# Who issues the 4 KB transfer of the negated row maxima: SyncE in its order, or ScalarE behind its own copy

## Chip, cores and metric

One Trainium2 chip, 8 cores, one program on all of them. Each pair of cores works on one of the four sequences, and the two cores of a pair each produce half of the 256 output columns. The metric is the device time in microseconds (us) of the slowest core, the median of the runs. No data pass between cores.

## What is computed

The reference is a two-layer gated decoder block on x (4 sequences, 512 tokens, 256 columns) with a context of the same shape. Cut to what matters here, each layer begins with 16-head cross attention:

```
q, k, v = layernorm(x) @ Wq + bq, ctx @ Wk + bk, ctx @ Wv + bv      # 16 heads of 16 columns
scores  = q k^T / sqrt(16)   (+ bias[h, row - column] in layer 0)
x       = x + tanh(gate) * softmax(scores) v   (then @ Wo + bo in layer 1)
```

Layer 0 then has a feed-forward block with a sine in it, layer 1 a mixture of 16 experts with soft dispatch. Everything is float32 in the reference; the kernel gets near it by splitting numbers into high and low halves of bfloat16 or float16.

## The kernel before, in words

The program is written per engine, by hand. Each engine has one list of instructions that it follows in order, and semaphores tie the lists together. There are four stages: attention of layer 0, feed-forward, attention of layer 1, experts. The change touches only the two attention stages (`attention_layer`, called with layer 0 and 1; `biased` is true in layer 0).

**Stacks.** Queries and keys of one head lie as 96 rows ("stacks", `KROWS`: three bfloat16 parts of 16 columns in six combinations) by 512 tokens in the tiles `qs` and `ks`. The first four heads are spread on TensorE (line 256); the others go out to memory and come back through SyncE's queue (L196 stores the parts, L208 loads stacks).

**Two passes over a head.** The softmax needs the row maximum before the exponent is taken, and the scores are wanted transposed. So TensorE makes the scores of head d twice. In `maxima(d, g)` (L545) it makes them with the query on the partitions, two tiles of 512 columns at a time, "step" 2d+g; VectorE adds the bias from a slab (`slabh`, layer 0 only) and reduces to the row maximum (L793 in layer 0, L798 in layer 1). In `scores(d, kt)` (L560, and L565, L567 with the bias) it makes them transposed, 4 tiles for each head, with two extra rows of `qs` (rows 96 and 97, `KROWS:KALL`) that hold 8 minus the row maximum as a high and a low part. ScalarE then takes exp (L696), VectorE or GpSimd makes the low half (L818, L971), and TensorE multiplies with the values (L586, L588), six score tiles later.

**The negated maxima.** For a pair p of heads (2p, 2p+1): VectorE negates and splits them (L804 to L811), TensorE turns them into 16 partitions by 128 (`turn_neg`, L594), ScalarE copies them from PSUM into the tile `negT` (`copy_neg`, L708), and a DMA of 4 KB brings them into the two rows of `qs`. This DMA is `store_neg` (L466) on SyncE before. There are 8 for each layer, 16 in all. `scores` of the pair waits for it (L555):

```
if kt == 0 and d % 2 == 0:
    pe.wait_ge(neg_in[d // 2 % 2], (layer * PAIRS // 2 + d // 4 + 1) * 16)
```

**Order of the work.** The loop over c = 0..15 on each engine is the steady state: TensorE makes scores of head c, the maxima steps of head c+4 (steps 8 and 9 in c = 0 belong to head 4; step 12 is the first of c = 2 and belongs to head 6), and the products of the tiles six places back. At the end of an even c comes `turn_neg(c/2 + 1)`, and ScalarE has `copy_neg(c/2 + 1)` at the same place. Pair 0 comes ahead of the loop, pair 1 at the end of c = 0, and pair 1 is wanted at the start of c = 2. A bank of maxima may be written again once VectorE has taken the step two before it.

**SyncE's order in layer 0.** All DMAs of the kernel are issued by SyncE (SP), each behind the ones ahead of it: constants, x, weights; slabs 0 to 3; parts and stacks of the near heads, slabs 4 and 5; then parts of keys 8 to 15, `store_neg(0)`, parts of queries 8 to 15, the four stack loads, and in the loop:

```
if c and c - 1 + NSLAB < H:
    sp.wait_ge(scores_made, c * NT)
    load_slab(c - 1 + NSLAB)
```

Six slab buffers are used in turn, so slab 6 is the first that waits for a buffer; it is 320 KB (`slabh`) and 160 KB (`slabl`). At c = 0 the loop loads `vectors` (640 KB, L527) and then does `store_neg(1)`; slab 6 follows at c = 1, slab 7 at c = 2. VectorE waits for slab d ahead of the first maxima step of head d (L784).

Of the kernel before, what the change touches and what calls it, by code (L numbers as in the profile page):

```python
# [52 lines left out]
KROWS = TERMS * DH  # L53
KALL = KROWS + 2
# [302 lines left out]
def attention_layer(k, a, layer):  # L357
# [6 lines left out]
    max0, tile0, pair0, head0 = layer * 2 * H, layer * TILES, layer * PAIRS, layer * H  # L364
# [3 lines left out]
    neg_cut, neg_turned, neg_copied, neg_in = k.neg_cut, k.neg_turned, k.neg_copied, k.neg_in  # L368
# [23 lines left out]
    def raw_piece(i):  # L392
        size = KC * F // WP
        return raw[:, i % WP * size:(i % WP + 1) * size]

    def raw_weight(i):
        w, n = divmod(i, WP)
        size = KC * F // WP
        whole = a["L0_ffn_W1"].rearrange("p c f -> p (c f)") if w == 0 else a["L0_ffn_W2"].rearrange("p f d -> p (f d)")
        return whole[:, n * size:(n + 1) * size]  # L400
# [8 lines left out]
    def negates(c):  # L409

        return c % 2 == 0 and c + 2 < H
# [5 lines left out]
    with ExitStack() as local:  # L417
        def sb(n, shape, dt=F32):
            return local.enter_context(nc.sbuf_tensor(f"a{layer}_{n}", shape, dt))
# [9 lines left out]
        negT = sb("negT", [4 * NT, 2, P], BF16)  # L429
# [23 lines left out]
        with nc.Block() as block:  # L453
            @block.sync
            def _(sp):
                def load_slab(d):

                    for dst, dram in ((slabh, k.exth_dram), (slabl, k.extl_dram)):
                        row = dram.ap()[d:d + 1, :]
                        sp.dma_start(dst[:, d % NSLAB, 0:SLAB_USED], bass.AP(dram, row.offset, [[1, P], [1, SLAB_USED]]))\  # L460
                            .then_inc(slab_in[d % NSLAB], 16)

                def store_neg(p):

                    sp.wait_ge(neg_copied, pair0 + p + 1)
                    sp.dma_start(k.qs[KROWS:KALL, 2 * p:2 * p + 2, :], negT[:, p % 2, :]).then_inc(neg_in[p % 2], 16)  # L466

                def store_parts(u):
                    for n in range(3):
                        pr.sp_part(sp, layer, u, n)  # L470

                def load_stacks(u, others):
                    pr.sp_stacks(sp, layer, u, others)

                if biased:
                    sp.dma_start(k.const[:, :], a["const"]).then_inc(const_in, 16)
                    for i in range(2):
                        sp.dma_start(k.x[:, 2 * i:2 * i + 2, :], a["x"][:, 2 * i:2 * i + 2, :]).then_inc(x_in[i], 16)
                    sp.dma_start(k.ctxT[:, :, :], a["ctxT"]).then_inc(ctx_in, 16)
                    for n in (KEY, QUERY, 2):  # L480
                        sp.dma_start(k.wt[0][:, n], a["L0_w"][:, n]).then_inc(w0_in[n], 16)

                    sp.wait_ge(ext_cut, 3)
                    wide = lambda t: t.ap().rearrange("h (b n) -> (h b) n", n=P)
                    sp.dma_start(wide(k.exth_dram), exth[:, :].bitcast(F32)).then_inc(ext_stored, 16)
                    sp.dma_start(wide(k.extl_dram), extl[:, :]).then_inc(ext_stored, 16)
                    sp.wait_ge(ext_stored, 32)
                    for d in range(4):
                        load_slab(d)
                    store_parts(0)  # L490
                    load_stacks(0, 1)
                    load_slab(4)
                    store_parts(KC)
                    load_stacks(KC, 1)
                    load_slab(5)
                    store_parts(1)
                    store_neg(0)
                    store_parts(KC + 1)
                    for u in (1, KC + 1):
                        for n in range(2):  # L500
                            load_stacks(u, n)
                else:
                    store_parts(1)
                    for n in range(2):
                        load_stacks(1, n)
                    store_parts(KC)
                    load_stacks(KC, 1)
                    store_neg(0)
                    store_parts(KC + 1)
                    for n in range(2):  # L510
                        load_stacks(KC + 1, n)
                for c in range(H):
                    if biased:
# [4 lines that stand above are left out]
                        if c in W_AT:  # L518
                            i = W_AT.index(c)
                            if i >= WP:  # L520
                                sp.wait_ge(k.w_low, i - WP + 1)
                            sp.dma_start(raw_piece(i), raw_weight(i)).then_inc(k.w_in[i % WP], 16)
                        if c == 2:
                            sp.dma_start(mu[:, :, :], a["L1_ffn_mu"]).then_inc(mu_in, 16)
                            sp.dma_start(k.bv[0:1, :], a["bv"]).then_inc(k.bv_in, 16)
                        if c == 0:
                            sp.dma_start(k.vectors[:, :, :].rearrange("p n d -> p (n d)"),  # L527
                                         a["vectors"].to_broadcast([P, VECTORS * D])).then_inc(k.vectors_in, 16)
                        if 0 <= c - W1_AT < 4:
                            sp.dma_start(k.wt[1][:, c - W1_AT], a["L1_w"][:, c - W1_AT]).then_inc(k.w1_in, 16)  # L530
                    if negates(c):
                        store_neg(c // 2 + 1)

            @block.tensor
            def _(pe):
                def maxima(d, g):
# [150 lines left out]
            def _(act):  # L687
# [16 lines left out]
                def copy_neg(p):  # L704
                    act.wait_ge(neg_turned, pair0 + p + 1)
                    if p >= 2:
                        act.wait_ge(neg_in[p % 2], (layer * PAIRS // 2 + p // 2) * 16)
                    act.activation(negT[:, p % 2, :], turn_bank(p), ACT.Copy).then_inc(neg_copied, 1)  # L708

                def weight_high(i):  # L710

                    act.wait_ge(k.w_in[i % WP], (i // WP + 1) * 16)
                    act.activation(k.weight_piece(i)[0], raw_piece(i), ACT.Copy).then_inc(k.w_high, 1)
# [35 lines left out]
                if biased:  # L749
                    copy_neg(0)  # L750
                for t in range(2):
                    pr.act_values(act, layer, t, v_bank(t))
                if not biased:
                    copy_neg(0)
# [4 lines left out]
                for c in range(H + 2):  # L759
                    for kt in range(NT):  # L760
                        if c < H:
                            exp(c, kt)
                        if kt == 2 and c >= 2:
                            take_out(c - 2)
                    if biased and c in CUT_AT:
                        weight_high(CUT_AT.index(c))
                    if negates(c):
                        copy_neg(c // 2 + 1)
                    if biased and c == 2:
                        act.wait_ge(k.vectors_in, 16)  # L770
                        for n, gate in ((4, 0), (0, 1), (1, 2)):
                            act.activation(k.vectors[:, n, :], k.vectors[:, n, :], ACT.Copy,
                                           scale=k.gate[:, gate:gate + 1]).then_inc(k.bias_gated, 1)
# [688 lines left out]
def flamingo_kernel(nc, a, out):  # L1462
    with ExitStack() as ctx:
# [73 lines left out]
        k.sel_flat[KEY] = k.combine.out[:, :, :].rearrange("p t d -> p (t d)")[:, 0:3 * NEAR * KROWS // 2]  # L1537
        k.sel = [flat.bitcast(BF16).rearrange("p (n h d t) -> p n h d t", n=3, h=NEAR, d=DH) for flat in k.sel_flat]
        attention_layer(k, a, 0)
        ffn_layer(k, a)  # L1540
        attention_layer(k, a, 1)
        expert_layer(k, a, out)

# [64 lines left out]
```

## Time and profile before

| | us |
|---|---|
| median of 3 runs | 338.77 (338.54 to 340.67) |
| the profiled execution | 336.6 |
| its span (slowest core, core 5) | 334.7 |
| PE / DVE / ACT / POOL busy | 258.5 / 245.7 / 158.5 / 151.6 |
| the other cores' spans | 319.6 to 331.5 |

Between the profiled execution's time and its span lie 1.9 us. PE is TensorE, PEld its weight loads, DVE VectorE, ACT ScalarE, POOL GpSimd, SPq the issuing queue of SyncE. A row of the timeline has start, duration, engine, line, operation, tiles, and in brackets how long the engine sat idle before it and what released it. A row of DMA issues has the tile, the issuer, the count, the size and the time from issue to landing. Attention of layer 0 ends near 148 us, attention of layer 1 runs from 186 to near 285 us.

### The profile page before, as it was taken

How to read it: one execution, taken by the hardware profiler on the slowest of the kernel's cores; microseconds unless marked ns; L12 is line 12 of the kernel's file. 1: busy time of each engine (PE TensorE's matmuls, PEld its weight loads, DVE VectorE, ACT ScalarE, POOL GpSimd, SP SyncE). 2: the span in 40 equal slices, each digit the busy share in tenths (PEclk: the TensorE clock that was granted, in tenths of full speed). 3: DMA queues.
4: the chain of work that ended last, by engine and by line, in shares of the span. 5: the costliest groups of instructions: out<-in, count | busy, mean ns of one | idle time of the engine just before them, and what ended most of it. 6: DMA issues, size and time to landing. Idle time of an engine off the chain costs nothing. (4 is left out here: it accounts for less than half of the span.)

```text
span 334.7 us, 5395 instructions; the slowest of 8 cores (319.6 to 334.7 us)
## 1 busy us (share of the span) xinstructions
PE 258.5 (77%) x1960; PEld 152.7 (46%) x1960; DVE 245.7 (73%) x504; ACT 158.5 (47%) x322; POOL 151.6 (45%) x159
## 2 busy tenths in 40 slices
PE   4398619599859948879858596998677878799895
PEld 1143404255425525637746343424333445556685
DVE  2947527669998995866999627399999999584212
ACT  3356224267625744646853235256554659324410
POOL 5803232449983993208344611067775787100000
PEclk9969978789987996999999879559977877999978
DMA  7695497926561601004200351600000000230000
GB/s 185 121 159 153 101 270 166 305 56 169 147 162 30 181 37 35 2 1 139 51 0 0 100 135 49 184 5 3 1 2 0 2 0 2 68 140 2 0 0 32
DMA packets 19525, 26.76 MB, mean 80 GB/s; under 512 B 1957, under 2 KB 14506, under 8 KB 19370
## 3 DMA queue, kind: packets, MB, share of 16 engines
q1 hardware_dynamic: 19498, 26.41, 30.5%
q8 instruction: 15, 0.25, 0.3%
q14 instruction: 12, 0.10, 0.1%
HBM read 20.87 MB, written 5.47 MB: 79 GB/s over the span
## 5 line engine op out<-in xcount | busy, mean ns | idle before, releaser
L696 ACT ACTIVATE prob<-a_sb 128x512 f32<-128x512 f32 x128 | 74.5, 596 | 69.9 <-PE a_sb L567 45.3
L971 POOL TENSOR_TENSOR remn<-prob 128x512 f16<-128x512 f32 x68 | 78.4, 1168 | 53.0 <-ACT prob L696 52.7
L560 PE MATMUL a_sb<-qs,ks 98*128 98x512 bf16 x128 | 56.5, 443 | 12.6 <-DMA qs<-a_negT 11.4
L545 PE MATMUL a_mb<-ks,qs 96*128 96x512 bf16 x128 | 45.8, 449 | 18.2 <-DVE a_mx L798 8.6
L818 DVE TENSOR_TENSOR remn<-prob 128x512 f16<-128x512 f32 x60 | 55.4, 940 | 4.0 <-ACT prob L696 3.9
L586 PE MATMUL a_ob<-v,prob 128*128 128x49 bf16 x512 | 46.1, 192 | 6.5 <-DVE remn L818 6.5
L793 DVE CUSTOM_DVE_ANT_0 a_mb<-a_mb,a_slabh 128x512 f32<-128x512 f32 x64 | 42.7, 711 | 7.6 <-issue 4.8
L586 PEld LDWEIGHTS a_ob<-v,prob 128*128 128x128 bf16 x512 | 39.1, 102 | 14.5 <-DVE remn L818 7.6
L588 PE MATMUL a_ob<-v,remn 128*128 128x33 bf16 x512 | 43.7, 183 | 0.0
L588 PEld LDWEIGHTS a_ob<-v,remn 128*128 128x128 f16 x512 | 34.9, 101 | 16.4 <-issue 7.3
L798 DVE TENSOR_REDUCE a_mx<-a_mb 128x2 f32<-128x1024 f32 x32 | 38.5, 1214 | 1.8 <-PE a_mb L545 1.7
L565 PE MATMUL a_sb<-a_slabh,anti 128*128 128x256 f32 (+1 forms) x64 | 39.0, 610 | 0.0
L545 PEld LDWEIGHTS a_mb<-ks,qs 96*128 96x128 bf16 x128 | 11.7, 107 | 33.4 <-DVE a_mx L798 14.5
L567 PE MATMUL a_sb<-a_slabl,antih 128*128 128x256 f16 (+1 forms) x64 | 24.6, 384 | 0.0
L173 POOL TENSOR_TENSOR prob<-prob,part 128x512 f32<-128x512 f32 x5 | 5.8, 1155 | 39.8 <-ACT part L167 34.4
L560 PEld LDWEIGHTS a_sb<-qs,ks 98*128 98x128 bf16 x128 | 13.3, 104 | 18.1 <-issue 9.9
L1051 PE MATMUL ff_yb<-w2p,ff_hidp 128*128 128x256 f32 x96 | 13.0, 286 | 6.5 <-POOL ff_hidp L1166 5.3
L1166 POOL TENSOR_TENSOR ff_hidp<-remn,ff_hidp 128x512 fp32r<-128x512 f32 x8 | 10.5, 1319 | 11.5 <-DVE remn L1135 11.5
L1051 PEld LDWEIGHTS ff_yb<-w2p,ff_hidp 128*128 128x128 f32 x96 | 11.8, 188 | 8.0 <-POOL ff_hidp L1166 6.3
L307 POOL TENSOR_TENSOR v<-remn,v 128x256 bf16<-128x256 f32 x8 | 5.1, 668 | 22.7 <-ACT v L303 22.7
L157 PE MATMUL a_sb<-a_work,wt 128*128 128x512 f32 x16 | 11.6, 876 | 4.2 <-ACT a_work L732 3.4
L567 PEld LDWEIGHTS a_sb<-a_slabl,antih 128*128 128x128 f16 x64 | 6.7, 105 | 16.4 <-issue 14.5
(227 smaller groups left out, 467.4 us busy)
## 6 DMA issues: line engine op xcount, KB each, us to landing
a_slabh<-bias_high SPq DMA_DIRECT2D x16, 320.0 KB, 4.9
a_slabl<-bias_low SPq DMA_DIRECT2D x16, 160.0 KB, 5.8
a_work<-in_L_ffn_W SPq DMA_DIRECT2D x8, 256.0 KB, 5.0
wt<-in_L_w SPq DMA_DIRECT2D x7, 256.0 KB, 5.1
key_stacks<-part SPq DMA_DIRECT2D x3, 384.0 KB, 2.5
ks<-key_stacks SPq DMA_DIRECT2D x2, 576.0 KB, 6.8
qs<-query_stacks SPq DMA_DIRECT2D x2, 576.0 KB, 7.7
qs<-in_L_ffn_w SPq DMA_DIRECT2D x1, 1024.0 KB
```

What stands on the lines that cost most here:

```text
L545: mm = pe.matmul(mbank[step % 2][:, m, :], k.qs[0:KROWS, d, t * P:t * P + P], k.ks[0:KROWS, d, :], start=True, stop=True)
L560: mm = pe.matmul(sbank[n % 2][:, :], k.ks[0:KALL, d, kt * P:kt * P + P], k.qs[0:KALL, d, :], start=True, stop=True)
L565: pe.matmul(sbank[n % 2][:, 0:cols], k.anti[:, :], slabh[:, d % NSLAB, x0:x0 + cols].bitcast(F32R), start=False, stop=True, skip_group_che ...
L567: mm = pe.matmul(sbank[n % 2][:, 0:cols], k.antih[:, :], slabl[:, d % NSLAB, x0:x0 + cols], start=False, stop=True, skip_group_check=True)
L586: pe.matmul(obank[buf][:, qt * 64:qt * 64 + VW], hi(buf, kt, qt), k.v[:, kt, d, :], start=kt == 0 and qt == 0, stop=False, skip_group_chec ...
L588: mm = pe.matmul(obank[buf][:, qt * 64:qt * 64 + VLO], remn[:, buf, kt, qt * P:qt * P + P], k.v[:, kt, d, 0:VLO], start=False, stop=kt == ...
L696: act.activation(prob[:, d % 2, kt, :], sbank[n % 2][:, :], ACT.Exp).then_inc(exp_done, 1)
L793: ins = dve.tensor_tensor_reduce(out=mbank[step % 2][:, m, :], in0=mbank[step % 2][:, m, :], in1=back, scale=1.0, scalar=LOWEST, op0=ALU.a ...
L798: dve.tensor_reduce(mx[:, p % 2, d % 2, 2 * g:2 * g + 2], mbank[step % 2][:, :, :], AX.X, ALU.max)\
L818: dve.tensor_tensor(remn[:, d % 2, kt, :], prob[:, d % 2, kt, :], high[:, d % 2, kt, 1::2], ALU.subtract).then_inc(lo_dve, 1)
L971: pool.tensor_tensor(remn[:, c % 2, kt, :], prob[:, c % 2, kt, :], high[:, c % 2, kt, 1::2], ALU.subtract).then_inc(lo_pool, 1)
L1051: last = pe.matmul(y_of(j), hidp[:, hp, u % HR, j * P:j * P + P], k.w2p[:, wp, u, :], start=u == 0 and n == 0 and j % 2 == 0, stop=u == FT ...
```

## The change

`store_neg` is removed from SyncE's list, in all places; its DMA, with the same wait, now stands in ScalarE's list directly behind the copy that fills `negT`. Nothing else changes.

```
--- before.py
+++ after.py
-                def store_neg(p):
-                    sp.wait_ge(neg_copied, pair0 + p + 1)
-                    sp.dma_start(k.qs[KROWS:KALL, 2 * p:2 * p + 2, :], negT[:, p % 2, :]).then_inc(neg_in[p % 2], 16)
...
                     store_parts(1)
-                    store_neg(0)
                     store_parts(KC + 1)
...
                     load_stacks(KC, 1)
-                    store_neg(0)
                     store_parts(KC + 1)
...
-                    if negates(c):
-                        store_neg(c // 2 + 1)
...
                     act.activation(negT[:, p % 2, :], turn_bank(p), ACT.Copy).then_inc(neg_copied, 1)
+                    act.wait_ge(neg_copied, pair0 + p + 1)
+                    act.dma_start(k.qs[KROWS:KALL, 2 * p:2 * p + 2, :], negT[:, p % 2, :]).then_inc(neg_in[p % 2], 16)
```

SyncE before, layer 0, from the parts of the far keys to slab 7 (L196 and L208 parts and stacks, L466 the negated maxima, L460 the slabs, L522 a weight piece):

```order
L196 DMA key_stacks<-part 128x3x512
L196 DMA key_stacks<-part 128x2x512
L196 DMA key_stacks<-part 128x512
L466 DMA qs<-a_negT 2x8x128
L196 DMA query_stacks<-part 128x3x512
...
L208 DMA qs<-query_stacks 96x6x512
L527 DMA vectors<-in_vectors 128x1280
L466 DMA qs<-a_negT 2x8x128
L460 DMA a_slabh<-bias_high 128x640
L460 DMA a_slabl<-bias_low 128x640
L522 DMA a_work<-in_L_ffn_W 128x512
```

The same place of SyncE after the change:

```order
L196 DMA key_stacks<-part 128x3x512
L196 DMA key_stacks<-part 128x2x512
L196 DMA key_stacks<-part 128x512
L196 DMA query_stacks<-part 128x3x512
...
L208 DMA qs<-query_stacks 96x6x512
L520 DMA vectors<-in_vectors 128x1280
L460 DMA a_slabh<-bias_high 128x640
L460 DMA a_slabl<-bias_low 128x640
L515 DMA a_work<-in_L_ffn_W 128x512
```

Both transfers of the negated maxima are gone from here; the order of all other transfers is as it was, and slab 6 follows `vectors` directly.

ScalarE before, layer 0, from the copy of pair 0 through the value tiles to pair 1 and the heads behind it:

```order
L708 ACTIVATE a_negT<-a_sb 16x128
L293 ACTIVATE remn<-a_sb 128x256
...
L303 ACTIVATE v<-remn 128x16x16 x4
L696 ACTIVATE prob<-a_sb 128x512 x4
L708 ACTIVATE a_negT<-a_ob 16x128
L696 ACTIVATE prob<-a_sb 128x512 x7
```

The same place of ScalarE after:

```order
L698 ACTIVATE a_negT<-a_sb 16x128
L700 DMA qs<-a_negT 2x8x128
L293 ACTIVATE remn<-a_sb 128x256
...
L303 ACTIVATE v<-remn 128x16x16 x4
L686 ACTIVATE prob<-a_sb 128x512 x4
L698 ACTIVATE a_negT<-a_ob 16x128
L700 DMA qs<-a_negT 2x8x128
L686 ACTIVATE prob<-a_sb 128x512 x7
```

The DMA stands between the copy and the next exp (or, for pair 0, the next value tile). Line numbers behind the removed lines are 8 or 10 lower than before.

## Rows read from the trace of the kernel before

**Rows 1.** Spans and granted clock of cores: core, span, mean clock.
```profile
core 1: 331.5 us, clock 0.887
...
core 5: 334.7 us, clock 0.878
```

**Rows 2.** Waits of core 5: who waited for what, us, times, longest.
```profile
PE a_sb L560 <- DMA qs<-a_negT: 11.4, 2, 7.5
```

**Rows 3.** Timeline of core 5, layer 0, ahead of the first scores.
```profile
35.11 0.27 ACT L708 ACTIVATE a_negT<-a_sb 16x128 bf16<-16x128 bf16 x1 [0.81 <-PE a_sb L594]
...
39.40 0.33 SPq L208 DMA_DIRECT2D qs<-query_stacks  x1
...
42.85 0.41 ACT L294 ACTIVATE v<-a_sb 128x256 bf16<-128x256 f32 x1
...
43.09 0.83 SPq L466 DMA_DIRECT2D qs<-a_negT  x1
...
49.95 0.59 PE L560 MATMUL a_sb<-qs,ks 98*128 98x512 bf16 x1 [7.52 <-DMA qs<-a_negT]
```

**Rows 4.** DMA issues of core 5, 39.3 to 40.7 us.
```profile
qs<-query_stacks SPq DMA_DIRECT2D x1, 384.0 KB, 5.5
```

**Rows 5.** Timeline of core 5, layer 0, c = 0 to c = 2.
```profile
53.41 0.51 SPq L527 DMA_DIRECT2D vectors<-in_vectors  x1
...
56.13 0.65 SPq L466 DMA_DIRECT2D qs<-a_negT  x1
...
57.32 0.43 SPq L460 DMA_DIRECT2D a_slabl<-bias_low  x1
...
64.03 0.61 PE L560 MATMUL a_sb<-qs,ks 98*128 98x512 bf16 x1 [3.90 <-DMA qs<-a_negT]
...
65.99 0.69 DVE L793 CUSTOM_DVE_ANT_0 a_mb<-a_mb,a_slabh 128x512 f32<-128x512 f32 x1 [2.81 <-DMA a_slabl<-bias_low]
```

**Rows 6.** DMA issues of core 5, 49.5 to 53.9 us.
```profile
vectors<-in_vectors SPq DMA_DIRECT2D x1, 640.0 KB, 10.4
```

**Rows 7.** DMA issues of core 5, 56.7 to 57.7 us.
```profile
a_slabl<-bias_low SPq DMA_DIRECT2D x1, 160.0 KB, 7.8
```

**Rows 8.** Windows of core 5: PE, PEld, DVE, ACT, POOL, clock, DMA share, GB/s.
```profile
64.00:66.00 2.00, 1.97 (x12) 1.06 (x13) 0.01 (x1) 0.60 (x1) 0.00 (x0) 0.50 1.00 366
```

**Rows 9.** Timeline of core 5, VectorE, first instruction of steps 12 and 15.
```profile
66.01 0.06 DVE L787 MEMSET a_tick<- 128x1 f32 x1
...
74.78 0.06 DVE L787 MEMSET a_tick<- 128x1 f32 x1
```

**Rows 10.** Timeline of core 7, VectorE, the same two steps.
```profile
56.64 0.06 DVE L787 MEMSET a_tick<- 128x1 f32 x1 [1.81 <-DMA a_slabl<-bias_low]
...
63.07 0.06 DVE L787 MEMSET a_tick<- 128x1 f32 x1
```

**Rows 11.** Timeline of core 1, VectorE at both steps, SyncE at slab 7.
```profile
63.44 0.06 DVE L787 MEMSET a_tick<- 128x1 f32 x1 [1.69 <-DMA a_slabl<-bias_low]
...
71.47 0.06 DVE L787 MEMSET a_tick<- 128x1 f32 x1
...
59.34 1.13 SPq L460 DMA_DIRECT2D a_slabl<-bias_low  x1
```

**Rows 12.** DMA issues of core 1, 58.5 to 60.4 us.
```profile
a_slabl<-bias_low SPq DMA_DIRECT2D x1, 160.0 KB, 9.7
```

**Rows 13.** The issue on SyncE, core 5: duration in ns, least, median, most.
```profile
L466 SPq DMA_DIRECT2D qs<-a_negT x16: 610/619/826, 43.1 to 276.6; - x16
```

**Rows 14.** Timeline of core 5, ScalarE behind a copy, layer 0 and layer 1.
```profile
81.85 0.60 ACT L696 ACTIVATE prob<-a_sb 128x512 f32<-128x512 f32 x1 [0.37 <-PE a_sb L567]
...
276.64 1.74 ACT L696 ACTIVATE prob<-a_sb 128x512 f32<-128x512 f32 x3
```

**Rows 15.** Windows of core 5, the loop of layer 1.
```profile
217.00:285.00 68.00, 53.71 (x596) 28.16 (x597) 66.94 (x80) 41.82 (x90) 47.55 (x44) 0.80 0.02 4
```

**Rows 16.** Timeline of core 5, first scores of layer 1.
```profile
217.11 0.61 PE L560 MATMUL a_sb<-qs,ks 98*128 98x512 bf16 x1 [0.35 <-ACT v L294]
```

## The prediction

> **What bounds the kernel now.** I read the spans of the cores first, then the waits, then the timeline around the waits, and last the DMA issues there. The profiled execution took 336.6 us on core 5, whose span is 334.7; core 1 follows with 331.5 [rows 1]. The median of the runs is 338.77, 0.6% above the profiled one; I work out the sum on the profiled execution and take the difference in us from the median.
>
> The waits show what the change is about: TensorE's scores of core 5 sat idle 11.4 us for the transfer of the negated maxima, in two waits, the longest 7.5 [rows 2]. The timeline shows the first. ScalarE had copied pair 0 at 35.11 + 0.27 = 35.4, but SyncE issued the transfer only at 43.09, since its list had the slab and stack transfers ahead; the first scores began at 49.95 [rows 3]. So the 4 KB took up to 6.9 us from its issue. The other wait is that of pair 1 at c = 2: issued 56.13, scores at 64.03 [rows 5]. `vectors`, 640 KB, issued at 53.41, landed 10.4 us later, at 63.8 [rows 5, 6]: the small transfer came out just behind the large one ahead of it on the same issuer. Slab 6 stands behind both: issued at 57.32, landed 7.8 us later, at 65.12 [rows 5, 7]. In the window 64 to 66 the DMA share is 1.00 [rows 8]: the transfers are then limited by moving bytes, not by their issue.
>
> The reader is to see one more thing. VectorE waits for slab 6 too: its step 12 began at 65.99, after 2.81 us idle [rows 5]. The same wait is there on core 7 (step 12 at 56.64, 1.81 idle) and core 1 (63.44, 1.69 idle) [rows 10, 11]. In the loop of layer 1 VectorE is busy 66.94 of 68 us [rows 15]. So VectorE sets the pace, and the point from which it does so in layer 0 is set by a 480 KB slab, and not by the 4 KB.
>
> **The change part by part.** *Pair 0, layer 0.* ScalarE would issue at about 35.5 instead of 43.09. Even with the 6.9 us that this transfer took in the crowded queue [rows 3] it lands at 42.4. The next thing the first scores need is the last value tile, taken at 42.85 + 0.41 = 43.3 [rows 3]. They begin at about 43.5: 49.95 - 43.5 = 6.4 us earlier for TensorE. The maxima of head 4, a few matmuls on, need the near query stacks, issued 39.40, landed 5.5 later, at 44.9 [rows 3, 4], which costs about 1 of these.
>
> *Pair 1, layer 0.* Its copy moves forward with the rest, so it is issued near 56.13 - 6.4 = 49.7. Scores of c = 2, which TensorE was ready for at 64.03 - 3.90 = 60.1 [rows 5], would be reached near 53.7 and without a wait, if the transfer needs no more than 4 us.
>
> *What is late next.* Now slab 6. Behind the change it follows `vectors` directly, and is issued some 3 us earlier, but `vectors` is issued when its stack loads are, and these wait for stores that were themselves in the backlog. The bytes ahead of slab 6 are the same but for 8 KB. I keep its landing at 65.1; VectorE's step 12 begins then and not at 65.99: 0.87 us on core 5. On core 1 the same term is about 0.1, as step 12 already began with the landing [rows 11]. TensorE runs ahead by at most two maxima steps and then waits in c = 3. So of 6.4 + 3.9 = 10.3 us taken from before TensorE's c = 2, only 0.87 reaches VectorE by itself.
>
> *Catching up.* From step 12 to step 15 core 5 needed 74.78 - 66.01 = 8.77 us [rows 9], since TensorE had only begun c = 2 and had the lower clock, 0.50, that is 1.2 GHz, after its idle stretch [rows 8]. Core 7, with a shorter wait, needed 63.07 - 56.64 = 6.43 [rows 10]. The difference is 2.34. With the change TensorE, ScalarE and GpSimd have done their part of c = 2 while VectorE waits, so up to 2.34 could come back; but TensorE idles longer before the slab and will again be at the lower clock for the steps behind. The bounds are 0 and 2.34; I take the middle, 1.2.
>
> *ScalarE's cost.* No DMA is issued by ScalarE in this trace, so the cost is bounded by SyncE's: 610 to 826 ns for each issue [rows 13], with perhaps 0.1 for the wait on its own copy. I take 0.7, for 16 issues. They hold back the exp behind. Pair 0 has nothing behind it: ScalarE is idle until the next value tile, in both layers. In the loops the exp behind a copy starts 0.7 later; in layer 0 ScalarE had 0.37 us idle before the exp after that [rows 14], the shortest such gap, and two score banks and VectorE's own backlog lie behind it. I cost these at nothing. If that cover is gone, each costs 0.7 - 0.37 = 0.33. Only in the tail of layer 1, after the last copy, three exps follow without a gap [rows 14] and VectorE lives off them: 0.4 there, bounds 0 and 0.9.
>
> *Layer 1 otherwise.* First scores were released by a value tile, after 0.35 us [rows 16], not by the transfer: nothing to gain. SyncE has nothing urgent there.
>
> *The sum.* -0.87 - 1.2 + 0.4 = -1.7 us on core 5. 338.77 - 1.7 = 337.1.
>
> One rule of the Trainium skill bears on this. The row shows 4 KB that came out behind 640 KB of the same issuer [rows 5, 6]. The page "DMA: Bandwidth & Descriptors", section "Queues, rings and completion order", states that SyncE and ScalarE have separate rings on the same 16 DMA engines, served in turn packet by packet; by that rule pair 1 overtakes the backlog. Its section "Issuing engines are not separate DMA queues" states that issuing from several engines saves only the issue time. By the second the 4 KB would share the bytes' time with the backlog and win nothing but the issue, and rival C's time would be the likely one; by the first the sum above holds. No row of this trace can tell them apart, as all transfers are SyncE's.
>
> **The rivals.**
> A. *The early start is kept.* If slab 6 lands earlier too, because it is issued 3 us earlier and SyncE has no wait ahead of it, VectorE starts step 12 with TensorE's gain. For it: in both waits of [rows 2] the transfer was last. Against it: the DMA share of 1.00 [rows 8], and the landing in order behind `vectors`. It would give 338.77 - 6.4 + 0.4 = 332.8.
> B. *ScalarE becomes the one that holds the others.* The mechanism is its list behind each of the 14 copies in the loops: no exp can start while the DMA is issued. If exp is what VectorE lives off in the loop, as in the tail, an issue of 0.83 with 0.1 for the wait costs 0.93 - 0.37 = 0.56, times 14 is 7.8, less the gain of 2.1 without the tail term: 344.5. It decides from the point where hold minus gap (0.37) exceeds 2.1 / 14 = 0.15, a hold of 0.52 on each. For it: the hold is above that. Against it: VectorE busy 66.94 of 68 [rows 15], with work of its own queued.
> C. *The change doesn't do what it says for pair 1.* ScalarE's transfer waits in the same backlog. Issued near 50, it lies behind the stack loads but ahead of `vectors` (53.41), so it lands before 63.8. TensorE then reaches c = 2 late but before the slab; step 12 is unmoved, the catching up is lost: 338.77 - 0.87 + 0.4 = 338.3.
> D. *Nothing comes of it.* The slowest core is one like core 1, where step 12 already began at the landing (0.1 to gain) and slab 7, issued at 59.34, lands 9.7 later, at 69.0 [rows 11, 12], so that step 14 begins there at best and step 15 one step of 6.43 / 3 = 2.1 us later [rows 10], at 71.2 instead of 71.47. That leaves 0.3, and the tail takes it back: 338.77 - 0.3 + 0.4 = 338.9.
>
> **How the numbers follow.** Forecast 0.45, A 0.13, B 0.08, C 0.10, D 0.24. A measurement of this kernel can tell about 1% from no change, 3.4 us: below 335.4 is faster, above 342.2 slower. All of A and 0.05 of the forecast (all 2.34 back, no tail cost, and the slowest core better placed) are faster: 0.18. B alone is slower, a part of it by less than 1%: 0.06. The rest, 0.76, is within 1%. The range goes to 334.0, past the forecast's own lower end (338.77 - 0.87 - 2.34 = 335.6) and halfway to A, and to 339.8, which takes in D with a tail of 0.9 and the beginning of B.
>
> **What would show it.** Right: the first scores of core 5 in layer 0 near 43.5 with no wait for the transfer; scores of c = 2 without one; VectorE idle for 5 us or more until slab 6 at about 65; ScalarE's DMA rows 0.6 to 0.8 us long; gaps in exp of layer 1 not longer. Wrong: slab 6 landing several us earlier (A); VectorE's busy share in layer 1 falling with waits for exp (B); scores of c = 2 still released by the transfer (C); steps 12 to 15 as slow as before on the slowest core (D).

## The result and the profile after

The changed kernel took 340.08 us (median of 20 runs, 336.29 to 348.71), the kernel before on the same chip 337.10 (20 runs, 332.22 to 345.81). The ratio is 1.0123, with an interval of 1.0073 to 1.0173: the change makes the kernel 1.2% slower, where 0.5% faster was forecast. All ratios here compare undisturbed runs alone, so they need not go with the medians, and a kernel with a single such run has none. Two further comparisons gave 1.0009 and 1.0059 (below), so the size is less sure than the interval says.

The profiled execution took 340.28 us. The first view is the spans and granted clocks of the cores, which answer to [rows 1]:

```profile
core 1: 338.4 us, clock 0.831
...
core 6: 335.7 us, clock 0.868
core 7: 338.5 us, clock 0.868
```

In this execution cores 0, 1, 6 and 7 have long stretches at a granted clock of 0.81, which is neither 1.2 nor 2.4 GHz, and the experts stage of core 7 (48.4 us) and of cores 0 and 1 (45.5 and 48.0) stands in them. Two cores of each of two kernels below (the last transfer alone, all but the last) show it in that stage too, and what brings it stays open.

The waits of core 7, the slowest, answer to [rows 2]: who waited for what, us, times, longest.

```profile
DVE a_tick L779 <- DMA a_slabl<-bias_low: 12.0, 1, 12.0
...
PE a_sb L550 <- DMA qs<-a_negT: 8.5, 4, 3.9
PE a_mb L535 <- DMA qs<-query_stacks: 4.3, 1, 4.3
```

TensorE still waits for the small transfer, 8.5 us in four waits. And VectorE now waits 12.0 us for slab 6. The timeline of core 7 shows both. First ScalarE (ACTq is its issue of a DMA), answering to [rows 3]:

```profile
32.69 0.27 ACT L698 ACTIVATE a_negT<-a_sb 16x128 bf16<-16x128 bf16 x1 [0.81 <-PE a_sb L584]
32.99 1.11 ACTq L700 DMA_DIRECT2D qs<-a_negT  x1
...
52.15 0.63 ACTq L700 DMA_DIRECT2D qs<-a_negT  x1
```

Then TensorE, with the first scores and those of c = 2, answering to [rows 3, 5]:

```profile
40.90 0.39 PE L550 MATMUL a_sb<-qs,ks 98*128 98x512 bf16 x1 [0.89 <-ACT v L294]
...
46.87 1.01 PE L535 MATMUL a_mb<-ks,qs 96*128 96x512 bf16 x2 [4.33 <-DMA qs<-query_stacks]
...
59.82 0.61 PE L550 MATMUL a_sb<-qs,ks 98*128 98x512 bf16 x1 [3.85 <-DMA qs<-a_negT]
```

And SyncE and VectorE, with the start of steps 12 and 15, answering to [rows 5, 9, 10]:

```profile
54.55 0.50 SPq L520 DMA_DIRECT2D vectors<-in_vectors  x1
...
56.55 0.75 SPq L460 DMA_DIRECT2D a_slabl<-bias_low  x1
```

```profile
70.43 0.06 DVE L779 MEMSET a_tick<- 128x1 f32 x1 [12.01 <-DMA a_slabl<-bias_low]
...
76.85 0.06 DVE L779 MEMSET a_tick<- 128x1 f32 x1
```

The first scores are released by the value tile at 40.90 and not by the transfer: the 7.5 us wait of [rows 3] is gone. TensorE then waits 4.33 for the near query stacks, and pair 1, issued at 52.15, is used at 59.82, 7.7 us later. In [rows 5] the same transfer took 64.03 - 56.13 = 7.9 from SyncE. It went from ScalarE, ahead of `vectors` (54.55), and was not faster. On six of the eight cores c = 2 was released by this transfer, 4.1 to 8.2 us after its issue (6.7 in the mean); before it was all eight, 4.7 to 7.9 (6.5). Slab 6, issued 56.55, lets VectorE go at 70.43, 13.9 us later.

The issues on ScalarE, duration in ns, least, median, most, answering to [rows 13]:

```profile
L700 ACTq DMA_DIRECT2D qs<-a_negT x16: 620/621/1109, 33.0 to 273.0; - x16
```

The median is 0.62 us; the 1.11 is the first on the core, at 32.99 in the timeline above.

### The profile page after: what moved, and what is told of

The parts are those of the page before. It is cut to its first block and busy times, and to the rows that moved or that the text cites. A ratio compares the mean times of both kernels' runs of the same rounds, so it can differ in the third digit from the quotient of the medians.

```text
span 338.5 us, 5395 instructions; the slowest of 8 cores (323.6 to 338.5 us)
## 1 busy us (share of the span) xinstructions
PE 263.2 (78%) x1960; PEld 156.9 (46%) x1960; DVE 247.1 (73%) x504; ACT 158.3 (47%) x322; POOL 151.6 (45%) x159
## 5 line engine op out<-in xcount | busy, mean ns | idle before, releaser
L550 PE MATMUL a_sb<-qs,ks 98*128 98x512 bf16 x128 | 55.8, 438 | 13.3 <-DMA qs<-a_negT 8.5
L785 DVE CUSTOM_DVE_ANT_0 a_mb<-a_mb,a_slabh 128x512 f32<-128x512 f32 x64 | 42.7, 712 | 5.3 <-issue 5.1
L555 PE MATMUL a_sb<-a_slabh,anti 128*128 128x256 f32 (+1 forms) x64 | 39.3, 614 | 0.0
L535 PEld LDWEIGHTS a_mb<-ks,qs 96*128 96x128 bf16 x128 | 11.3, 105 | 40.4 <-DVE a_mx L790 13.9
L555 PEld LDWEIGHTS a_sb<-a_slabh,anti 128*128 128x128 f32 x64 | 13.7, 214 | 0.9 <-issue 0.6
```

Source lines behind the costliest of these rows:

```text
L535: mm = pe.matmul(mbank[step % 2][:, m, :], k.qs[0:KROWS, d, t * P:t * P + P], k.ks[0:KROWS, d, :], start=True, stop=True)
L550: mm = pe.matmul(sbank[n % 2][:, :], k.ks[0:KALL, d, kt * P:kt * P + P], k.qs[0:KALL, d, :], start=True, stop=True)
L555: pe.matmul(sbank[n % 2][:, 0:cols], k.anti[:, :], slabh[:, d % NSLAB, x0:x0 + cols].bitcast(F32R), start=False, stop=True, skip_group_che ...
L785: ins = dve.tensor_tensor_reduce(out=mbank[step % 2][:, m, :], in0=mbank[step % 2][:, m, :], in1=back, scale=1.0, scalar=LOWEST, op0=ALU.a ...
```

## The experiments

Fifteen kernels ran in four groups, each group on one chip with the kernel before beside it; some of the fifteen are repeats. Most are cut from one pattern: the DMA of pair p is issued by ScalarE where a condition holds and by SyncE in its old place where not.

```
+    def by_act(p):
+        return CONDITION
...
                 def store_neg(p):
+                    if by_act(p):
+                        return
...
                     act.activation(negT[:, p % 2, :], turn_bank(p), ACT.Copy).then_inc(neg_copied, 1)
+                    if by_act(p):
+                        act.wait_ge(neg_copied, pair0 + p + 1)
+                        act.dma_start(k.qs[KROWS:KALL, 2 * p:2 * p + 2, :], negT[:, p % 2, :]).then_inc(neg_in[p % 2], 16)
```

### Which part of the change costs it

**The kernel before, again.** No edit.

> The kernel before, unchanged, to see how far cores and executions differ by themselves. All theories: ratio 1.000, interval about +-0.005. If the spread of the slab-6 time between cores (56.6 to 66.0 us in the first profile) is luck of the transfers, this profile has a spread and a mean (61.0) that differ by some us from the first one; if it belongs to the kernel, the mean is within 1 us of 61.0.

Measured: 333.82 against 334.76, ratio 1.0022 (0.9972 to 1.0071). This is what the method gives for no change.

**Pair 0 alone by ScalarE.** `CONDITION` is `p == 0`.

> Only pair 0 of each layer is issued by ScalarE, the other 14 transfers by SyncE as before. Theory 1 (the early start of TensorE is what costs, through more traffic at the same time or a lower clock behind a longer wait for slab 6): ratio 1.01, as for the whole change. Theory 2 (ScalarE's list held back in the loops costs): 0.995 to 1.000. Theory 3 (my forecast's reading, nothing but the slab counts): 0.995.

Measured: 334.97 against 334.76, ratio 1.0004 (0.9945 to 1.0064).

**Pairs 1 to 7 alone.** `CONDITION` is `p > 0`.

> Only pairs 1 to 7 are issued by ScalarE, pair 0 by SyncE in its old place. Theory 1: 1.000, as the first scores start as late as before. Theory 2: 1.01. Theory 3: 0.995 to 1.000, the wait of pair 1 goes and slab 6 takes its place.

Measured: 337.77 against 334.76, ratio 1.0101 (0.9979 to 1.0223). Theory 1, that the early start costs 1%, falls with pair 0 alone, whose interval ends at 1.0064; a cost or a gain of up to 0.6% is not excluded. The two intervals overlap, so the ratios alone do not put the cost in the loops, but the mean over the cores, given further down, does. One place in layer 0 is seen on core 0, ScalarE at c = 2, where three scalings of `vectors` stand behind the copy:

```profile
63.24 0.25 ACT L714 ACTIVATE a_negT<-a_ob 16x128 bf16<-16x128 bf16 x1
63.52 0.66 ACTq L717 DMA_DIRECT2D qs<-a_negT  x1
64.23 1.30 ACT L781 ACTIVATE vectors<-vectors,gate 128x256 f32<-128x256 f32 x3 [0.74 <-ACT a_negT L714]
65.44 1.06 ACT L702 ACTIVATE prob<-a_sb 128x512 f32<-128x512 f32 x2
```

The list is full there: copy, issue, scalings and exps follow without a gap, so the 0.66 is passed on. Steps 12 to 15 took 8.9 us in the mean of the eight cores here, and 7.7 in the profile of before; in the changed kernel, with the same list but an earlier TensorE, it was 6.9, so this place costs the change less than it does here.

**All by ScalarE, slab 6 ahead of `vectors`.** The change, with `vectors` loaded at c = 1 behind the slab:

```
-                        if c == 0:
+                        if c == 1:
                             sp.dma_start(k.vectors[:, :, :]...
```

> The whole change, and the 640 KB load of the vectors moved behind slab 6 in SyncE's list. If slab 6 is the gate of layer 0 in the changed kernel, VectorE's wait for it shortens by the time of 640 KB, some 2 us, and by more where slab 6 can be issued while the stack loads run; ratio 0.99 to 1.00 against before, and 0.98 to 0.99 against the changed kernel. If the loss sits in the loops (theory 2), the slab lands earlier and the time stays at 1.01.

Measured: 337.52 against 334.76 (6 runs), ratio 1.0102 (0.9899 to 1.0305). The interval is wide and holds both theories; putting the slab first was not shown to give the change a gain. Step 12 began at 63.5 in the mean, against 64.7 in the changed kernel, and steps 12 to 15 took 9.1.

**The change again.** No further edit.

> The changed kernel once more, beside before on one chip. Theory A (the change itself costs it, mostly in the loops): ratio 1.010 to 1.014 again. Theory B (the changed kernel's profile was hit by low granted clocks in its experts stage, which have nothing to do with the change): ratio nearer 1.005, and the experts stage at about 41 us on all but one or two cores. Under A by low clocks that the change brings, four or more core pairs with an experts stage of 45 us or more again.

Measured: 336.48 against 334.56, ratio 1.0009 (0.9947 to 1.0071). The interval leaves out theory A's 1.010 to 1.014 and holds B's 1.005. The profile fits neither: four cores had an experts stage of over 42.7 us (three at 46.0), and none of them a granted clock of 0.81 in that stage. So there is a second way to a long experts stage. It is not the change's alone, since core 3 of the kernel before has 46.0 too.

**Layer 0 alone, layer 1 alone.** `CONDITION` is `layer == 0`, and `layer == 1`.

> Only the 8 transfers of layer 0 by ScalarE. Theory A1 (the cost of the loops lies where transfers are crowded and ScalarE's list is tight, steps 12 to 15 and the waits for the transfer in layer 0): ratio 1.008 to 1.013. Theory A2 (each issue costs the same in either layer): about 1.005. Theory A3 (the cost is that of layer 1, where VectorE lives off exp and no transfer is late): about 1.000.

> Only the 8 transfers of layer 1 by ScalarE. Theory A1: ratio 0.998 to 1.002, the loop of layer 1 unchanged at 88.4 us. Theory A2: 1.005. Theory A3: 1.010, the loop of layer 1 some 2 to 3 us longer.

Measured: layer 0 alone 335.75, ratio 0.9955 (0.9901 to 1.0008); layer 1 alone 337.60, ratio 1.0079 (1.0024 to 1.0134). By these two times theory A1 falls and A3 holds: the cost is in layer 1, the layer in which no transfer is late and in which the forecast had put only 0.4 us. (A repeat of layer 0 alone, below, takes some of this back.) But it is not where A3 had it. The stretch from VectorE's first reduction of row maxima to the end of its work in the attention of layer 1 was 0.7 us longer in the mean (89.1 against 88.4), and this is all in its tail (18.0 against 17.2); the loop itself was 71.1 in both. And the experts stage, which the change does not touch, was 44.3 us against 41.8.

**A spare issue.** All real transfers stay on SyncE, and ScalarE issues a second one, to rows of `qs` that nothing reads.

```
+                    if p:
+                        act.wait_ge(neg_copied, pair0 + p + 1)
+                        if p > 1:
+                            act.wait_ge(spare_in, sp0 + (p - 1) * 16)
+                        act.dma_start(k.qs[KALL:KALL + 2, 2 * p:2 * p + 2, :], negT[:, p % 2, :]).then_inc(spare_in, 16)
```

> All 16 real transfers stay on SyncE; ScalarE issues, behind its copies of pairs 1 to 7 in both layers, a second one of the same size and shape from the same source to two unused rows of qs, for which only ScalarE itself waits, one pair later. Theory I (the time that ScalarE's list is held, 0.62 us for each of 14 issues): slower like the kernel with pairs 1 to 7 by ScalarE, ratio about 1.010. Theory L (not the issue, but the time that the transfer takes from ScalarE's queue, so that TensorE gets it later): ratio 0.998 to 1.003, and TensorE's waits for the transfer in pairs 2 to 7 of layer 0 not longer than before.

Measured: 333.64 against 334.56, ratio 0.9996 (0.9956 to 1.0035). By the time theory L holds. The profile speaks against it: three of the eight cores had an experts stage of 45.9 to 46.0 us, as in the kernel with layer 1 on ScalarE. I take from it only that the long stage can come without any real transfer having moved.

### Where in layer 1: the tail

Read by core, these profiles fall into two kinds. Take as the tail of layer 1 the time from the start of VectorE's last reduction of row maxima to the start of its last copy into `oT`, and as the experts stage the time from there to the start of its last `y`. Most cores have either 17.0 and 41.2, or 18.3 and 45.9 (sometimes 42.8), and the kind does not go with the number of the core. (There is a kind between. Of the 64 cores of all profiles that have no issue behind the last copy, nine have a tail of 17.7 to 18.0, seven of them with 41.2 in the experts and two, core 3 of the kernel before among them, with 46.0.) In the tail the last copy and its issue stand at the beginning. That gave theory T.

**The last transfer alone.** `CONDITION` is `layer == 1 and p == 7`: one of sixteen.

> Only one of the 16 transfers by ScalarE: that of pair 7 of layer 1, the last. Theory T (the cost is in the tail of layer 1: the issue holds back the exps behind the last copy, TensorE's idle time moves from the end of the tail to its beginning, and TensorE's clock then falls once more at the joint to the experts): ratio 1.005 to 1.010; on 3 or more cores of the profile the attention of layer 1 ends 18.3 us behind the last row maxima and the experts stage takes 42.7 us or more. Theory S (the cost is the sum of all issues in the loop of layer 1): ratio 0.999 to 1.002, 17.0 us and 41.2 us on 7 or 8 cores.

Measured: 344.62 (7 runs) against 335.84, no ratio of its own; a tail of 18.8 to 19.2 on all eight cores and an experts stage of 42.8 to 46.8 (two of the cores, 45.7 and 46.8, with a stretch at 0.81 in it).

**All but the last.** `CONDITION` is `not (layer == 1 and p == 7)`.

> The change without that one transfer. Theory T: ratio 0.994 to 1.000, the tail 17.0 us and the experts stage 41.2 us on 7 or 8 cores. Theory S: ratio 1.006 to 1.010.

Measured: 338.17 against 335.84, ratio 1.0062 (0.9972 to 1.0152); tails of 16.9 to 17.4 on all eight cores, experts 41.2 on six. The two others, 46.8 and 48.1, had the granted clock of 0.81 in the stage wherever it was not at 1.2 GHz. Theory T holds for the tails; for the time the interval holds both theories, and the ratio itself stands in theory S's range.

**A spare issue at the last pair alone.** As the spare kernel above, with `if layer == 1 and p == 7:`.

> All real transfers on SyncE; behind the copy of pair 7 of layer 1 alone, ScalarE issues a second transfer of the same size to two unused rows, which nobody waits for before the end of the stage. Theory T with the issue as what holds (0.62 us and the wait on the copy): like the kernel with only the last transfer on ScalarE, 3 or more cores with a tail of 18.3 us and experts of 42.7 us or more, ratio 1.005 to 1.010. If the time of the transfer itself matters instead: 0.999 to 1.002 and 41.2 us on 7 or 8 cores.

Measured: 341.93 against 335.84, ratio 1.0066 (0.9944 to 1.0188); a tail of 19.1 to 19.4 and an experts stage of 42.8 on all eight cores. The real transfer never moved, so it is the issue that holds.

These two kernels show the mechanism side by side. ScalarE in the tail, all but the last by ScalarE, core 7 (no issue behind the copy):

```profile
274.41 0.27 ACT L714 ACTIVATE a_negT<-a_ob 16x128 bf16<-16x128 bf16 x1 [0.81 <-PE a_ob L600]
274.79 1.74 ACT L702 ACTIVATE prob<-a_sb 128x512 f32<-128x512 f32 x3
```

And with the spare issue at the last pair, core 6:

```profile
273.95 0.27 ACT L711 ACTIVATE a_negT<-a_ob 16x128 bf16<-16x128 bf16 x1 [0.80 <-PE a_ob L597]
274.25 1.47 ACTq L714 DMA_DIRECT2D qs<-a_negT  x1
275.82 1.08 ACT L699 ACTIVATE prob<-a_sb 128x512 f32<-128x512 f32 x2 [1.61 <-PE a_ob L591]
```

From the start of the copy to the next exp it is 0.38 us there and 1.87 here. VectorE, the same two, first without the issue:

```profile
272.18 1.21 DVE L807 TENSOR_REDUCE a_mx<-a_mb 128x2 f32<-128x1024 f32 x1
...
273.93 9.09 DVE L827 TENSOR_TENSOR remn<-prob 128x512 f16<-128x512 f32 x9
...
289.22 0.69 DVE L1397 COPY m_oT<-m_bank 128x512 f32<-128x512 f32 x1 [1.43 <-PE m_bank L1244]
```

and with it:

```profile
271.73 1.21 DVE L806 TENSOR_REDUCE a_mx<-a_mb 128x2 f32<-128x1024 f32 x1
...
273.47 1.89 DVE L826 TENSOR_TENSOR remn<-prob 128x512 f16<-128x512 f32 x3
276.45 0.69 DVE L826 TENSOR_TENSOR remn<-prob 128x512 f16<-128x512 f32 x1 [1.10 <-ACT prob L699]
277.81 5.09 DVE L826 TENSOR_TENSOR remn<-prob 128x512 f16<-128x512 f32 x5 [0.67 <-ACT prob L699]
...
291.14 0.69 DVE L1396 COPY m_oT<-m_bank 128x512 f32<-128x512 f32 x1 [2.85 <-PE m_bank L1243]
```

Nine of VectorE's instructions run without a gap in the one; in the other it runs dry twice, 1.10 and 0.67 us, since in the tail it has no maxima of its own left and lives off exp. TensorE shows the rest: the windows of both cores, two of the tail and two of the joint to the experts, with PE, PEld, DVE, ACT, POOL, granted clock, DMA share, GB/s. Without:

```profile
274.00:276.00 2.00, 1.71 (x29) 1.25 (x30) 2.00 (x5) 1.43 (x4) 0.05 (x1) 1.00 0.03 8
...
282.00:284.00 2.00, 0.43 (x11) 0.27 (x8) 1.97 (x4) 0.87 (x3) 0.47 (x1) 1.00 0.02 4
...
286.00:288.00 2.00, 1.61 (x8) 0.52 (x6) 1.44 (x4) 1.74 (x3) 0.00 (x0) 1.00 0.00 0
288.00:290.00 2.00, 1.63 (x11) 1.37 (x12) 0.69 (x1) 0.60 (x1) 1.09 (x3) 1.00 0.31 49
```

With:

```profile
274.00:276.00 2.00, 0.85 (x18) 0.55 (x16) 1.36 (x3) 0.39 (x2) 0.00 (x0) 1.00 0.02 4
...
282.00:284.00 2.00, 1.84 (x43) 1.34 (x40) 1.97 (x4) 1.78 (x5) 1.04 (x1) 0.77 0.00 0
...
286.00:288.00 2.00, 2.00 (x13) 0.93 (x14) 1.15 (x4) 1.57 (x2) 0.00 (x0) 0.58 0.00 0
288.00:290.00 2.00, 1.73 (x5) 0.30 (x2) 0.29 (x1) 0.25 (x2) 0.01 (x1) 0.57 0.00 0
```

TensorE's idle time moves from the end of the tail (0.43 us busy of 2) to its beginning (0.85 of 2), and the clock is at 0.58 and 0.57, mostly 1.2 GHz, at the joint, where it is at 1.00, 2.4 GHz, in the other. On cores of this kind the clock falls once more inside the experts stage than on the others. Layer 1 alone by ScalarE has both kinds in one execution. Core 7, 45.9 us of experts:

```profile
285.00:290.00 5.00, 4.59 (x24) 2.30 (x24) 1.47 (x5) 2.19 (x4) 1.09 (x3) 0.66 0.12 26
...
315.00:320.00 5.00, 5.00 (x12) 3.36 (x12) 0.65 (x2) 2.57 (x4) 0.00 (x0) 0.50 0.00 0
```

Core 0, 41.2 us, which enters the experts stage 6 us earlier, in windows that lie 5 us earlier:

```profile
280.00:285.00 5.00, 4.11 (x28) 2.62 (x29) 2.21 (x6) 2.42 (x4) 1.09 (x3) 1.00 0.27 56
...
310.00:315.00 5.00, 4.44 (x31) 3.38 (x29) 1.67 (x5) 1.55 (x4) 0.00 (x0) 1.00 0.00 0
```

One dose effect has to be told. An issue of these two kernels is the first that the core's ScalarE makes: 1.11 to 1.25 us with the last alone, 1.18 to 1.47 with the spare one, against 0.62 for the same issue where fifteen went before. Core 0 of the kernel with the last alone:

```profile
L717 ACTq DMA_DIRECT2D qs<-a_negT x1: 1250/1250/1250, 278.2 to 278.2; - x1
```

So they show the mechanism at twice its dose, and their 8 of 8 is more than the change does.

**Layer 0 alone, again.**

> The 8 transfers of layer 0 by ScalarE once more, on another chip perhaps. Theory E (the earlier start of layer 0 is worth something when the tail of layer 1 is left alone): ratio 0.994 to 0.998. Theory N (the slab takes it all, and 0.9955 was chance): 0.999 to 1.003.

Measured: 339.09 against 335.84, ratio 1.0073 (0.9990 to 1.0156), on another chip than the 0.9955. Theory E falls: the 0.9955 does not come back. Neither value is outside what no effect allows, but this interval also holds theory A1's 1.008 to 1.013, so a cost in layer 0 is not excluded.

### The size, and the place of the issue

**The change a third time, and all but the last again,** on one chip.

> The changed kernel, beside the two others of this call. Theory T (its cost is the last issue in the tail of layer 1): ratio to before 1.005 to 1.012, and above that of the kernel without the last issue by 0.005 or more; a tail of 18.3 us or more on 3 or more cores. Theory G (a general cost of the other issues): no difference between the two.

> The change without the last issue of layer 1. Theory T: ratio 0.996 to 1.002, tail of 17.0 us and experts of 41.2 us on at least 7 of 8 cores where the granted clock has only its two usual levels. Theory G: as the changed kernel, 1.005 to 1.012.

Measured: the change 335.00 against 335.50, ratio 1.0059 (1.0004 to 1.0115); all but the last 335.29, ratio 1.0024 (0.9961 to 1.0088). Each had one core with a long tail, so theory T's three or more in the changed kernel was missed. The difference, 0.35%, is of the sign that theory T wants, smaller than its 0.5% and smaller than its uncertainty; in the medians there is none.

**The last issue later.** The change, with pair 7 of layer 1 issued behind an exp of head 13. It stands three exps behind the copy, not seven as the expectation says.

```
+                    if layer == 0 or p < 7:
+                        issue_neg(p)
...
                         if c < H:
                             exp(c, kt)
+                        if layer == 1 and (c, kt) == (13, 2):
+                            issue_neg(7)
```

> The change with the last issue of layer 1 seven exps later, behind exp of tile 2 of head 13, in a row of exps without a gap; the transfer is wanted one head later. Theory H (the hold decides by where it stands: directly behind the copy TensorE and VectorE have nothing else to do): tail of 17.3 us or less and experts of 41.2 us on 6 or more cores, ratio 0.997 to 1.003. Theory P (any 0.6 us taken from ScalarE in the tail has the same effect): 18.3 us or more and 42.7 us or more on 3 or more cores, ratio 1.005 to 1.012.

Measured: 333.65 against 335.50, ratio 1.0030 (0.9964 to 1.0096); tails of 17.0 to 17.5 and experts of 41.2 on all eight cores. This is what theory H forecast: the same 0.62 us, three exps later, did not make the long kind on any core. But the changed kernel beside it made it on one core only, so this profile alone is weak evidence against theory P; its ratio lies in theory H's range and its interval reaches into P's.

### All profiles together

| where the last issue stands | kernels, cores | tail 18.3 or more | experts 42.7 or more |
|---|---|---|---|
| not on ScalarE, or three exps later | 8, 64 | 2 | 6 |
| behind the copy, 0.62 us | 7, 56 | 19 | 21 |
| behind the copy, 1.1 to 1.5 us | 2, 16 | 16 | 16 |

The first row is before, its repeat, pair 0, layer 0 (twice), all but the last (twice), last later; the second is the change (three times), pairs 1 to 7, slab first, layer 1, the spare issue at every pair; the third is the last alone and the spare issue at the last. Averaged over all cores, the second row is longer than the first by 0.3 us in the tail (17.5 against 17.2) and by 1.2 us in the experts stage (42.8 against 41.6). This shows that the issue behind the last copy makes the long kind more frequent.

How much of the time it explains is another matter. The mean of the seven of the second row is 1.0067, and of the seven ratios of the first (the kernel before itself has none) 1.0024. The difference of 0.4% rests on single values that are each uncertain by 0.4 to 2%. In the mean this is about as much as the difference itself, so neither its sign nor its size is settled. And the rows differ in more than the last issue, since the second has more kernels in which ScalarE issues pairs 1 to 6 as well.

Less noisy than the slowest core is the mean of the eight cores' spans, over the same runs as the ratios. Against the kernel before on the same chip, with twice the standard error:

| by ScalarE | mean span, us |
|---|---|
| nothing (before again) | +0.2 (1.0) |
| pair 0 | -0.1 (1.2) |
| pairs 1 to 7 | +2.8 (1.0) |
| layer 0 | +0.7 (1.3) |
| layer 1 | +2.2 (1.7) |
| all but the last of layer 1 | +2.8 (1.4), +2.0 (1.0) |
| all, the last later | +1.3 (0.9) |
| all (the change, second and third time) | +0.6 (0.8), +1.4 (1.1) |

The cost is in pairs 1 to 7, and taking the last issue away did not bring it back. So the tail is a mechanism that is shown, and not shown to be the main cost of the change. The profiles point to layer 0 as well: VectorE began its last maxima step there (step 31) at 119.2 us in the mean of the eight kernels that have all of layer 0's transfers on ScalarE and no other edit of that layer, and at 117.3 in the five with no issue of ScalarE's in layer 0. That is 1.9 us, with 0.9 for twice the standard error, of which 1.2 us are left at VectorE's first reduction of layer 1. No experiment was made to find what in layer 0 brings it.

None of the fifteen kernels was shown to beat the kernel before.

## Why the prediction was wrong, point by point

**The first scores.** Right, and a little too cautious: forecast 43.5 for core 5, measured 42.7 there and 40.90 on core 7, released by the value tile, with no wait for the transfer. (Core 3 alone still waited for it, 2.35 us.) The near query stacks then cost TensorE 4.33 us on that core, where I had put about 1.

**Pair 1 without a wait.** Wrong on six cores of eight, and rival C had it. The transfer took 7.7 us on core 7 through the crowded DMA engines where I had allowed 4, and c = 2 waited 3.85. The Trainium skill's page "DMA: Bandwidth & Descriptors", section "Queues, rings and completion order", states that the two issuers have rings of their own, served in turn; that the 4 KB would overtake the backlog by it was my inference, and these 7.7 us do not bear it out. The page's section "Issuing engines are not separate DMA queues" states that several issuers save only the time of the issue; 7.7 against 7.9 us agree with that. The comparison is not clean, though: with pair 0 alone by ScalarE, so with TensorE early and pair 1 behind `vectors` on SyncE, the transfer took 7.1 to 11.3 us (9.6 in the mean of eight cores) against the 6.7 of the change. Whether these 3 us come of the place ahead of `vectors` or of the other issuer, no run tells apart.

**Slab 6.** Right that it decides and that it does not come earlier. The means of eight cores for the start of step 12 are 61.0 to 65.8 us over the ten profiles with pair 0 on ScalarE (63.5 in the mean) and 61.1 to 62.8 over the seven without (62.0). So nothing of TensorE's lead reached VectorE, and my -0.87 was not there; the means lean the other way by 1.5. Pair 0 alone measured 1.0004, but its interval, 0.9945 to 1.0064, has room for 1.5 us (0.45%), so this may be a cost of the change; its cause stays open.

**Catching up.** Its direction is seen where the wait was long: steps 12 to 15 took 76.85 - 70.43 = 6.42 us on core 7, against 8.77 on core 5 [rows 9]; but core 7 had 6.43 already before [rows 10], so this pair of values shows nothing. In the mean of the cores it was 6.9 after and 7.7 before, and over all profiles that had both pair 0 and the loops on ScalarE (slab first left out) it was 7.1 against 7.35 over those with neither. The term of -1.2 measures -0.25 to -0.8.

**The loops' cost.** Taken as nothing. The stretch from step 15 to step 31 of layer 0 took 47.8 to 48.1 us in the means of the six profiles with nothing of ScalarE's there (47.9), and 48.2 to 49.5 in the ten with its transfers there (48.7; the spare issues had 48.4): about +0.8, inside the bound of 7 times 0.33 that I had named and not used. In the kernel with pairs 1 to 7 the cover failed at c = 2 too, with its three scalings behind the copy.

**The tail of layer 1.** This term failed by its size. I had +0.4, bounds 0 and 0.9, as so much time of ScalarE passed on to VectorE. On cores of the good kind that is about what it was: 17.1 against 17.0. On the others it was 18.3 - 17.0 = 1.3 and then 45.9 - 41.2 = 4.7 in the experts (1.6 where the stage took 42.8), together 2.9 (with 42.8) or 6.0 us, as TensorE's gap at the beginning of the tail is followed by a lower clock behind it. In the mean of all cores of the table's first two rows it is 0.3 + 1.2 = 1.5 us. I had read the tail as a matter of the exps' delay and had stopped the sum at the end of the stage. A kernel on eight cores takes the time of its slowest, so one such core among those that began late is enough.

**The step that failed.** The two gains of the sum, -0.87 and -1.2, measured nothing (or the wrong way) and -0.25 to -0.8; the loops, put at nothing, measured about +0.8 in layer 0; and the tail, put at +0.4, measured 1.5 in the mean of the cores. With these the sum is near 1.5 to 2 us longer in place of 1.7 shorter. No one of the terms turned the sign alone.

**The rivals.** B was right in the mechanism, ScalarE's list behind a copy. Its size, 0.56 for each of 14 copies, did not come, and whether the copies ahead of the last have a share is open, since the kernel without the last issue was no faster than the change. C was right on c = 2 but expected a small gain. A and D did not come about.

What stays open is the share of each in the 1.2%: the tail's is about 0.4% by the profiles (1.5 us), and not confirmed by the times; the long stretches at 0.81 in the changed kernel's first profile lengthened the experts stage of core 7 by 48.4 - 41.2 = 7.2 us, and I can't say whether the change has a part in them. And the change measured 0.1%, 0.6% and 1.2% slower in three comparisons.

## What to carry to other kernels

An issue of a DMA costs its engine 0.6 us, and where it stands matters: put it behind work that keeps the consumers busy, not directly behind the producer in a tail where they live off that engine. The others are not free for that: the kernels with all but the last were no faster than the change. The wait at the head of the list is not the gain: ask which transfer is late next, and move nothing for the sake of an engine that will then wait for a slab. And do not stop a sum at the end of a stage when TensorE's idle time moves within it, since in these profiles the granted clock of the next stage went with that.

## What the runs showed of the hardware

- The first DMA that ScalarE issued on a core took 1.1 to 1.5 us in every profile that has one; in the changed kernel the median of the 16 issues was 0.62.
- A transfer of 4 KB issued by ScalarE needed 4.1 to 8.2 us to its use in the crowded stretch, where it was waited for (7.7 on core 7), and one of SyncE 4.7 to 7.9 in the kernel before.
- The granted clock of the experts stage has a few fixed courses, which differ by a whole stretch at 1.2 GHz: stage times of 41.2, 42.8 and 45.9 to 46.0 us on nearly all cores without a stretch at 0.81. An issue of 0.62 us behind the last copy of the stage before goes with 19 long tails on 56 cores, against 2 on 64 without it there. Even with the same code some cores of one execution take the one and some the other.
